# W_one by seven block products, and t of the second token half from T1 and B11

**Profiler page.** How to read it: one execution, slowest core, us unless ns; L and a number is a source line. 1 busy time by engine, 2 the same in 40 slices (tenths; PEclk the granted TensorE clock), 3 DMA queues, 4 the chain that set the end, 5 groups by cost and what they waited for, 6 DMA issues and landing times.

```text
span 230.9 us, 3247 instructions
## 1 busy us (share of the span) xinstructions
PE 224.1 (97%) x1105; PEld 186.9 (81%) x1105; DVE 157.7 (68%) x228; ACT 108.8 (47%) x165; POOL 2.6 (1%) x6
## 2 busy tenths in 40 slices
PE   6699999999999999999999999999999999999995
PEld 1579998877888888887888888888888988888884
DVE  0689999999897989898897684315229990230264
ACT  3585797575554746556664655123253250020320
POOL 1000000000000000000000000000000300000000
DMA  4985141024423223240204312593500100000027
GB/s 150 336 280 192 32 150 55 26 70 146 144 53 113 72 94 86 81 122 22 92 3 112 105 45 71 173 360 105 185 32 24 45 0 3 0 0 0 3 81 282
DMA packets 16304, 22.77 MB, mean 99 GB/s; under 512 B 2594, under 2 KB 10690, under 8 KB 16290
## 3 DMA queue, kind: packets, MB, share of 16 engines
q1 hardware_dynamic: 16290, 22.59, 30.2%
HBM read 20.48 MB, written 2.10 MB: 98 GB/s over the span
## 4 chain that ended last, share of the span: by engine, by line
PE 94%; DMA 2%; SPq 1%; DVE 1%; ACT 0%; issue 0%
PE psum L959 39%; PE psum L1010 34%; PE psum L999 5%; PE psum L1178 4%; PE psum L1023 4%; PE psum L1199 2%; PE psum L1247 2%; DMA full<-x_t 2%; PE psum L969 2%; PE psum L978 1%; PE psum L1262 1%; DVE parts L674 1%; SPq L327 0%; SPq L330 0%; ACT parts L539 0%
## 5 line engine op out<-in xcount | busy, mean ns | idle before, releaser
L1010 PE MATMUL psum<-parts,w_hi 128*128 128x512 f32 x224 | 70.0, 393 | 0.0
L959 PE MATMUL psum<-parts,w_hi 128*128 128x512 f32 x176 | 47.4, 391 | 1.4 <-DVE parts L674 1.4
L1010 PEld LDWEIGHTS psum<-parts,w_hi 128*128 128x128 f32 x224 | 39.9, 189 | 7.3 <-issue 0.4
L1010 PE MATMUL psum<-parts,w_lo 128*128 128x512 f32 x112 | 43.7, 390 | 0.0
L959 PEld LDWEIGHTS psum<-parts,w_hi 128*128 128x128 f32 x176 | 32.6, 188 | 8.5 <-ACT w_hi L536 1.8
L674 DVE TENSOR_TENSOR w_lo<-w_raw,w_hi 128x256 fp32r<-128x256 f32 (+4 forms) x45 | 22.0, 508 | 25.1 <-ACT w_hi L611 21.1
L959 PE MATMUL psum<-parts,w_lo 128*128 128x512 f32 x88 | 27.1, 389 | 0.0
L1010 PEld LDWEIGHTS psum<-parts,w_lo 128*128 128x128 f32 x112 | 21.0, 188 | 4.6
L674 DVE TENSOR_TENSOR parts<-full,parts 128x1024 fp32r<-128x1024 f32 (+1 forms) x18 | 19.7, 1103 | 6.7 <-ACT parts L539 3.7
L959 PE MATMUL psum<-early_act,w_hi 128*128 128x512 f32 x88 | 23.7, 391 | 0.0
L743 DVE TENSOR_TENSOR full<-psum,full 128x512 f32<-128x512 f32 x24 | 16.5, 687 | 5.7 <-ACT full L512 3.3
(11 more groups left out here) (105 smaller groups left out, 284.1 us busy)
## 6 DMA issues: line engine op xcount, KB each, us to landing
w_raw<-w_gate_up SPq DMA_DIRECT2D x10, 512.0 KB, 3.4
b_raw<-b_gate_up SPq DMA_DIRECT2D x72, 48.0 KB, 2.0
full<-x_t SPq DMA_DIRECT2D x6, 512.0 KB, 7.2
w_raw<-w_down SPq DMA_DIRECT2D x11, 256.0 KB, 2.8
out_t<-full SPq DMA_DIRECT2D x7, 256.0 KB, 2.3
full<-x_t SPq DMA_DIRECT2D x4, 256.0 KB, 4.8
w_raw<-w_one SPq DMA_DIRECT2D x4, 256.0 KB, 2.8
b_raw<-b_gate_up SPq DMA_DIRECT2D x8, 96.0 KB, 2.4
```

Source lines behind the costliest of these rows:

```text
L959: mm = nc.tensor.matmul(out[:, n, :], w, v[:, n, :], start=first and w is w_h and v is v_h, stop=False)
L1010: mm = nc.tensor.matmul(out, w, v[k], start=first and k == 0 and w is w_h and v is v_hi, stop=closes and k == 1 and w is w_l, skip_group_c ...
```

**Old kernel.**

| | us |
|---|---|
| median of 3 runs | 232.84 |
| lowest, highest | 232.83, 233.43 |
| profiled execution, its time | 232.69 |
| profiled execution, its span | 230.9 |
| TensorE busy | 224.1 (97%) |
| VectorE busy | 157.7 (68%) |
| ScalarE busy | 108.8 (47%) |

**Reference program.**

```python
# x: (8 sequences, 128 tokens, 512); W_gate, W_up: (1376, 512); W_down: (512, 1376)
gate = lora_add(jnp.einsum('bnh,fh->bnf', x, W_gate), x, A_gate, B_gate)
up = lora_add(jnp.einsum('bnh,fh->bnf', x, W_up), x, A_up, B_up)
act = jax.nn.silu(gate) * up
x = x + lora_add(jnp.einsum('bnf,hf->bnh', act, W_down), act, A_down, B_down)   # x1
...
base = jnp.einsum('bsi,oi->bso', x, W)                       # W_one: (512, 512)
low = jnp.einsum('bsi,bir->bsr', x, labelers_A)              # t
delta = jnp.einsum('bsr,or->bso', low, lora_B_w) * LORA_SCALING
return x + base + delta
```

**Modification.** W_one is a 2 by 2 matrix of 256x256 blocks, and x1 a 2 by 2 matrix B11, B12, B21, B22 of row pairs and token halves. The product is made by the seven block products of the Winograd form, from four sums of weights (S1 to S4) and four of x1 (T1 to T4), in place of eight. Each sum is made by VectorE, in fp32, and split into hi and lo. Partial products that several outputs share are added into `x_full` by VectorE between TensorE's uses of one pair of banks. T1 is B12 - B11, so the products of t for the second token half and row chunks 0 and 1 go over B11 and T1, four instead of two, and B12 is not split any more. Row chunks 2 and 3 of W_one are loaded earlier, into `full[:, 4]`. The output pieces come in another order, from other banks.

```diff
-        one_at = [2 * SLOT - 2 * H, 2 * SLOT - H, H, 0]
-        one_hi, one_lo = [[w[:, at:at + H] for at in one_at] for w in (w_hi, w_lo)]
-        one_raw = [w_raw[:, 0, 0:H], w_raw[:, 0, H:2 * H], w_raw[:, 1, H:2 * H], w_raw[:, 1, 0:H]]
-        x1_hi = [halves(parts[:, 11, :]), parts[:, 8:10, 0:HALF], act_hi[0], act_hi[2]]
-        x1_lo = [halves(parts[:, 15, :]), parts[:, 12:14, 0:HALF], act_lo[0], act_lo[2]]
+        one_at = {A11: 2 * SLOT - 2 * H, S1: 2 * SLOT - H, S2: 0, S3: H, S4: 2 * H, A22: 3 * H, A12: 4 * H}
+        one_left_by = {S4: HC, A22: 2 * HC, A12: FC - 1}
+        def one_block(part, b):
+            return part[:, one_at[b]:one_at[b] + H]
+        one_raw = [w_raw[:, 0, 0:H], w_raw[:, 0, H:2 * H], full[:, 4, 0:H], full[:, 4, H:2 * H]]
+        def one_loaded_block(half, rows):
+            raw = (w_raw[:, 0, :], full[:, 4, :])[half]
+            return raw.rearrange("p (k c) -> p k c", c=H)[:, :, rows * PAIR:(rows + 1) * PAIR]
+        def as_block(cols):
+            return cols.rearrange("p (k c) -> p k c", c=PAIR)
+        one_of = {A11: one_loaded_block(0, 0), A12: one_loaded_block(1, 0), A22: one_loaded_block(1, 1),
+                  S1: one_loaded_block(0, 1), S2: as_block(b_raw[:, 1, H:2 * H]), S3: one_loaded_block(0, 0),
+                  S4: one_loaded_block(0, 1)}
+        one_order = [A11, S1, S2, S3, S4, A22, A12]
+        x1_hi = [halves(parts[:, 11, :]), parts[:, 8:10, 0:HALF], act_hi[order[0]], act_hi[order[5]]]
+        x1_lo = [halves(parts[:, 15, :]), parts[:, 12:14, 0:HALF], act_lo[order[0]], act_lo[order[5]]]
+        mix_step = {T1: 1, T3: 2, T2: 3, T4: 4}
+        mix1_hi, mix1_lo = [{t: act[order[i]] for t, i in mix_step.items()} for act in (act_hi, act_lo)]
+        mix1 = {T1: halves(w_raw[:, 1, :]), T2: halves(full[:, 5, :]), T3: halves(sums[:, :]), T4: halves(w_raw[:, 1, :])}
...
-            sp.wait_ge(down_lo_ready, FC - 1)
-            load_one(2)
-            sp.wait_ge(down_lo_ready, FC)
-            load_one(3)
...
-                if i >= FC - 3:
-                    hi_of_one(i - (FC - 3))
+                if i == FC - 3:
+                    for k in range(2):
+                        act.wait_ge(one_loaded[k], 16)
+                    hi_of_one(A11)
+            act.wait_ge(one_sum_ready, 2)
+            hi_of_one(S1)
...
-            hi_of_one(2)
-            for c in range(HC):
+            act.wait_ge(one_sum_ready, 3)
+            hi_of_one(S2)
+            hi_of_one(S3)
+            for c in range(2):
                 act.wait_ge(x1_ready, c + 1)
-                if c == HC - 2:
-                    act.wait_ge(first_of_last_done, 1)
-                nc.scalar.copy(x1_hi[c], halves(x_full[:, c, :])).then_inc(x1_hi_ready, 1)
-            hi_of_one(3)
+                hi_of_x1(c, 0)
+            act.wait_ge(last_step_done, mix_step[T1] + 1)
+            for k in range(2):
+                hi_of_mix1(k + 1, T1, k)
+            act.wait_ge(x1_ready, 3)
+            for n in range(HALVES):
+                hi_of_x1(2, n)
+            act.wait_ge(last_step_done, mix_step[T2] + 1)
+            hi_of_mix1(3, T3, 0)
+            hi_of_mix1(4, T2, 0)
+            act.wait_ge(last_step_done, mix_step[T4] + 1)
+            hi_of_mix1(5, T4, 0)
+            act.wait_ge(one_sum_ready, 4)
+            hi_of_one(S4)
+            act.wait_ge(last_step_done, one_left_by[A22])
+            act.wait_ge(one_loaded[2], 16)
+            act.wait_ge(one_loaded[3], 16)
+            hi_of_one(A22)
+            act.wait_ge(x1_ready, 4)
+            hi_of_x1(HC - 1, 1)
+            hi_of_mix1(6, T2, 1)
+            act.wait_ge(x1_ready, 5)
+            hi_of_x1(HC - 1, 0)
+            hi_of_mix1(7, T3, 1)
+            hi_of_mix1(8, T4, 1)
+            hi_of_one(A12)
...
-                if i >= FC - 3:
-                    lo_of_one(i - (FC - 3))
+                if i == FC - 3:
+                    lo_of_one(A11)
+                if i == FC - 2:
+                    dve.wait_ge(one_lo_ready, 1)
+                    one_sum(one_of[S3], one_of[A11], one_loaded_block(0, 1), ALU.subtract)
+                    for k in range(2, HC):
+                        dve.wait_ge(one_loaded[k], 16)
+                    dve.wait_ge(one_sum_ready, 1)
+                    one_sum(one_of[S1], one_loaded_block(0, 1), one_of[A22], ALU.add)
+                    dve.wait_ge(b_down_ready, 1)
+                    one_sum(one_of[S2], one_of[A22], one_of[S3], ALU.subtract)
+                    lo_of_one(S1)
+                    dve.wait_ge(one_lo_ready, 2)
+                    dve.wait_ge(one_sum_ready, 3)
+                    one_sum(one_of[S4], one_of[A12], one_of[S2], ALU.subtract)
 
             dve.wait_ge(t_done, 3)
             for q in range(2 * HALVES):
@@ -919,35 +1018,108 @@
             for s in range(2):
                 dve.wait_ge(a_one_hi_ready, s + 1)
                 lo(a_one_hl[:, :, :, 1, s, :], a_one_loaded_columns(s), a_one_hl[:, :, :, 0, s, :], a_one_lo_ready)
-            lo_of_one(2)
-            def add_x(c):
+            lo_of_one(S2)
+            lo_of_one(S3)
+            def add_x(c, n=None):
                 dve.wait_ge(down_done, c + 1)
                 dve.wait_ge(x_again[c], 16)
-                at = psum[:, bank_of(c):bank_of(c) + 2, :].rearrange("p n c -> p (n c)")
-                nc.vector.tensor_tensor(x_full[:, c, :], at, x_full[:, c, :], ALU.add).then_inc(x1_ready, 1)
-            def lo_of_x1(c):
-                dve.wait_ge(x1_hi_ready, c + 1)
-                lo(x1_lo[c], halves(x_full[:, c, :]), x1_hi[c], x1_lo_ready)
+                at = psum[:, bank_of(c):bank_of(c) + 2, :]
+                out = halves(x_full[:, c, :])
+                if n is not None:
+                    at, out = at[:, n], out[:, n]
+                nc.vector.tensor_tensor(out, at, out, ALU.add).then_inc(x1_ready, 1)
+            def x1_half(c, n):
+                return x_full[:, c, n * HALF:(n + 1) * HALF]
+            def lo_of_x1(made, c, n):
+                dve.wait_ge(x1_hi_ready, made)
+                lo(x1_lo[c][:, n], x1_half(c, n), x1_hi[c][:, n], x1_lo_ready)
+            def mix1_of(out, k, a, b):
+                nc.vector.tensor_tensor(mix1[out][:, k], a, b, ALU.subtract).then_inc(mix1_ready, 1)
+            def lo_of_mix1(made, t, k):
+                dve.wait_ge(mix1_hi_ready, made)
+                lo(mix1_lo[t][:, k], mix1[t][:, k], mix1_hi[t][:, k], mix1_lo_ready)
 
             add_x(0)
-            for c in range(1, HC - 1):
-                add_x(c)
-                lo_of_x1(c - 1)
-            lo_of_x1(HC - 2)
-            add_x(HC - 1)
-            lo_of_x1(HC - 1)
-            lo_of_one(3)
+            add_x(1)
+            dve.wait_ge(down_lo_ready, FC)
+            dve.wait_ge(t_down_lo_ready, 1)
+            dve.wait_ge(x1_ready, 2)
+            for k in range(2):
+                mix1_of(T1, k, x1_half(k, 1), x1_half(k, 0))
+            for c in range(2):
+                lo_of_x1(c + 1, c, 0)
+            add_x(2)
+            dve.wait_ge(x1_ready, 3)
+            mix1_of(T3, 0, x1_half(2, 1), x1_half(0, 1))
+            dve.wait_ge(mix1_ready, 1)
+            mix1_of(T2, 0, x1_half(2, 1), mix1[T1][:, 0])
+            for k in range(2):
+                lo_of_mix1(k + 1, T1, k)
+            dve.wait_ge(mix1_lo_ready, 1)
+            dve.wait_ge(mix1_ready, 4)
+            mix1_of(T4, 0, x1_half(2, 0), mix1[T2][:, 0])
+            for n in range(HALVES):
+                lo_of_x1(n + 3, 2, n)
+            lo_of_mix1(3, T3, 0)
+            lo_of_mix1(4, T2, 0)
+            lo_of_mix1(5, T4, 0)
+            lo_of_one(S4)
+            lo_of_one(A22)
+            add_x(HC - 1, 1)
+            dve.wait_ge(x1_ready, 4)
+            dve.wait_ge(mix1_ready, 2)
+            mix1_of(T2, 1, x1_half(3, 1), mix1[T1][:, 1])
+            add_x(HC - 1, 0)
+            mix1_of(T3, 1, x1_half(3, 1), x1_half(1, 1))
+            dve.wait_ge(x1_ready, 5)
+            dve.wait_ge(mix1_ready, 7)
+            dve.wait_ge(mix1_lo_ready, 2)
+            mix1_of(T4, 1, x1_half(3, 0), mix1[T2][:, 1])
+            lo_of_x1(5, 3, 1)
+            lo_of_x1(6, 3, 0)
+            lo_of_mix1(6, T2, 1)
+            def add_one(o, n, bank, done, j, ready):
+                dve.wait_ge(done, j + 1)
+                nc.vector.tensor_tensor(x1_half(o, n), bank, x1_half(o, n), ALU.add).then_inc(ready, 1)
+            dve.wait_ge(mix1_ready, 8)
+            for j in range(2):
+                add_one(j, 0, one_up_bank(j), one_p1_done, j, one_p1_kept)
+            lo_of_mix1(7, T3, 1)
+            lo_of_mix1(8, T4, 1)
+            for j in range(2):
+                add_one(j, 1, one_p5_bank(j), one_p5_done, j, one_p5_kept)
             for s in range(2):
                 dve.wait_ge(t_one_part_ready, s + 1)
                 last = nc.vector.scalar_tensor_tensor(tokens_of(t_one, s), t_one_of(2 + s, s), LORA_SCALE,
```

(173 more changed lines are left out.)

**Estimate beforehand.** TensorE was taken to bound the kernel, busy without a gap from the down projection's last pass to its last product. Terms -1.79 + 1.57 + 0.2 gave about 0, so 232.8 us, within 231.4 to 233.9 us.

**Outcome.** Change in run time: +0.38%.

The changed kernel takes 233.33 us in the median of 22 executions (232.62 to 234.87), the kernel before 232.62 us beside it; the ratio is 1.0038, interval 1.0023 to 1.0052. The change makes the kernel slower: by 0.71 us between the medians, by 0.9 us by the ratio.

What follows compares the result with a forecast made beforehand.

Steps and rivals of the forecast that it cites:

- Four row chunks' 96 products become 84, t gets 8 more: 1.79 us less.: On TensorE, 12 fewer W_one products of 512 columns save 2.74 us; 8 more of 256 for t cost 0.95 us.
- TensorE's wait for VectorE's addition into the pair of banks that is used three times: In W_one, the third product into the reused banks waits for an addition behind t's two operations: an estimated 0.1 us.
- The sums delay the t chain of the down projection, and TensorE stalls 1.5 to 1.6 us.: Ahead of the down projection's t, the chain starts at 174.8 instead of 172.90 us, ends near 182.4; TensorE stalls on the path.
- 3.4 us for five operations of 0.68 us: VectorE's four block sums and one lo part after the last ring load, mostly chained, from about 171.4 to 174.8 us.
- VectorE is fast enough for the rest.: After the t chain, until x1's last row, VectorE has an estimated 15 us of work in 18 us, enough.
- The sum: about 0, 232.8 us.: Whole kernel: -1.79 us of TensorE work, +1.57 us of stall and +0.2 us of other waits give about no change.
- 0.2 us of waits: 0.1 us for the third product into the reused banks, plus 0.1 us for other new waits.

**Why the prediction was wrong.**

The prediction was 232.8 us, no change. The time was inside its range, but the kernel became slower, by 0.71 us between the medians and by a ratio of 1.0038 (1.0023 to 1.0052). Two things make the outcome. The main cause, which took the gain away, is the pause that the block sums put ahead of the down projection's short block: with the sums moved behind the chain of VectorE operations that makes t (the t chain), the kernel took 231.33 us at full clock, 1.28 us less than before and 1.76 us less than as changed. The pause cancels the gain of the seven block products and a little more, 0.28 us of the 0.98 us in the mean. The rest of the 0.98 us comes from executions in which TensorE's granted clock was lower; why they were more with the changed kernel was not found.

**Four row chunks' 96 products become 84, t gets 8 more: 1.79 us less.** Nearly right. The W_one stage went from 27.76 to 26.31 us, 1.45 us less. The missing 0.34 us lies, within 0.02 us, at one place: TensorE's wait for VectorE's addition into the pair of banks that is used three times is 0.28 us, and the first products behind it are 0.08 us slower. The prediction named this wait, and had it at 0.1 us.

**The sums delay the t chain of the down projection, and TensorE stalls 1.5 to 1.6 us.** Right in mechanism, too small in size. The chain of waits runs through the sums, and the stall is 1.92 us, from 180.58 to 182.50 us; the first two products behind it are another 0.08 us slower. The prediction took 3.4 us for five operations of 0.68 us. They took 3.65 us, from 171.08 to 174.73, since an operation that waits for the one before starts 0.72 or 0.82 us after it, and the lo part of S1 also waits for ScalarE. It also left out 0.14 us from the end of the chain to TensorE's first product. S1's sum starts 0.82 us after S3's and S4's 0.72 us after the lo part of S1, for which they wait; S2's, which waits for nothing unfinished, starts 0.61 us after S1's. For eight chained tensor_copy operations the Trainium skill, in "VectorE: DVE Perf Modes", section "The DRAIN you can't avoid", gives the same time with a semaphore after each as with one after the last. The trace differs for these additions and subtractions of 128x512 fp32, by 0.11 to 0.21 us for an operation that waits. The measurement decides.

Nearly the same pause in the kernel before, 1.82 us in its profile, made by four spare subtractions at that place and nothing else, cost 2.15 us at full clock. That pins the price on VectorE's queue ahead of t, and not on the block products.

**VectorE is fast enough for the rest.** Right. VectorE is busy for 18.6 us more in all. The prediction had 15 us of work in 18 us until x1's last row; VectorE worked from 182.4 to 199.4 us almost without a break, 17 us, and then waited 2.8 us for that row:

```profile
202.14 0.69 DVE L1031 TENSOR_TENSOR full<-psum,full 128x512 f32<-128x512 f32 x1 [2.79 <-PE psum L1375]
```

Even with the sums moved later it came only 0.6 us after the last down product, at no cost.

**The sum: about 0, 232.8 us.** This is the step that failed, and in two parts. First, its terms for the stall and for the wait in the W_one stage were too small: the stall was 1.92 us and not 1.57, with 0.08 us behind it, and the stage was 1.45 us shorter where the prediction, with its 0.2 us of waits, had 1.59. So the profile gives 0.55 us more where the sum gave about 0. In three comparisons the median of the fully clocked executions of the changed kernel was 0.28, 0.48 and 0.45 us above that of before, 0.12 to 0.21%. Second, the sum knew only one clock. In 8 of the 22 executions the clock was lower and the time 1.86 us more, which makes 0.68 us of the 0.98 us in the mean.

Where this clock goes is shown for two profiled executions; how often it goes is not settled. In one of the changed kernel at a mean clock of 0.993, TensorE waited 2.19 us at 8 us for the second row chunk of x, and then stood at half clock (1.2 GHz) from 11 to 14 us; everything after was only shifted. The kernel before with the late pause showed the same after a wait of 2.02 us, at half clock from 13 to 15 us. In the full clock profiles of the kernel before and of the changed one, without further edits, this wait was 1.4 to 1.5 us. In the kernel before, with TensorE held at that place until ScalarE had split the third row chunk, 5 of 6 executions had the low clock against 3 of 17 beside it. But waits of 2.09 and 2.58 us also passed at full clock. The Trainium skill, in "TensorE: Matmul & The Clock Gate", section "Part 1: The HAM clock gate (the "warmup" mystery)", says that the gate follows how busy the array has recently been, and that the point at which the clock rises differs from run to run, since the gate's watch does not start with the kernel. No run here shows whether the fall varies in the same way; if it does, the same pause may or may not be caught. Both did happen, a fall after 2.19 us of wait and none after 2.09 us.

Over all comparisons the changed kernel had the low clock in 21 of 46 executions and the kernel before in 11 of 70. Of 22 more of the kernel before no clock is on record; they took 232.15 to 233.43 us, less than any of its 11 at low clock (233.65 us and more). The stretch in question is code that the change did not touch, and the kernel before itself had it in 2 of 30, 6 of 23 and 3 of 17. Six spare products in the wait, or the first products held back, left it in 3 of 12 each. And the share moved as much with an edit that comes 170 us later: with spare products in the late pause 1 of 12 was low, and 8 of 12 of the changed kernel beside it. Why the changed kernel had it more often stays open. ScalarE began on x's first piece anywhere from 4.1 to 5.4 us in profiled executions of the same code. Where it began at 4.1 us, TensorE waited 1.37 to 2.19 us for the second row chunk, and where it began at 5.4 us, 1.21 to 2.02 us (profiles in which nothing was edited at that place), so the early start does not decide the wait.

The late pause of 1.9 us never moved the clock in a trace, and filling it with products changed the fully clocked time by 0.17 us, less than those executions differ among themselves.

**What to carry to other kernels.**

Where TensorE has no idle time, the work saved on it is only half of the account: before adding work to an engine that is off the path, find the next hand-over that this engine owes to TensorE and the slack it has there, and put the new work behind it. Here the slack was 0.35 us, and 3.65 us of new work started the t chain 2.1 us later. At full clock, moving the five operations behind that chain turned a loss of 0.48 us into a gain of 1.28 us. When a median moves by less than 1%, list every execution with its granted clock before explaining it; a profile shows one kind only. Twelve executions are few for a share: it was 8 of 12 for one kernel and 1 of 12 for another that differs only far behind the place where the clock was seen to fall.

**What the runs showed of the hardware.**

The granted clock can fall to half for some 3 us in the first 15 us of a kernel: it did so once after TensorE had been busy from 1.3 to 7.9 us, but for 0.34 us, and then idle for 2.2 us, and it did not in an execution with 2.1 us of idle time at the same place. Executions at a mean clock of 0.993 or less took about 1.7 us more (1.86, 1.65 and 1.49 us between the medians of the two kinds in the three comparisons of the changed kernel). A pause of 1.8 to 1.9 us in the middle of a run of full work was not followed by a fall in any of six traces. On VectorE, additions and subtractions of 128x512 fp32 start 0.61 us after the one before when they wait for nothing unfinished, and 0.72 or 0.82 us after it when they wait for it.
